# Issuing the second half of the value weights and the output weights from ScalarE's queue

### What does this kernel compute?

```python
qkv = jnp.einsum('bsd,od->bso', x, w_qkv) + b_qkv      # x: layernorm of the input
scores = jnp.einsum('bhqd,bhkd->bhqk', q, k) * scale + alibi   # causal mask
out = jnp.einsum('bhqk,bkhd->bqhd', softmax(scores), v).reshape(B, S, D)
out = jnp.einsum('bsd,od->bso', out, w_out) + b_out
x = x + layernorm(out)
h = silu((y @ w_gate.T) * s_gate) * ((y @ w_up.T) * s_up)      # y: layernorm of x
x = x + layernorm((h @ w_down.T) * s_down)
```

### Which lines change?

SyncE issues only the first half of the value weights. The four loads of the second half (512 KB each) are issued by ScalarE once it has copied the last values of the first half. The eight output weight loads (512 KB each) are issued by ScalarE, one at the end of each of its steps for heads 16 to 23, instead of by SyncE at the same head numbers of its own loop. ScalarE's copy of the last values has waited for the matmuls that the explicit waits of SyncE waited for.

```diff
-            def load_wv(half, first, last):
-
-                wait(sp, v_done, half * TT)
+            def load_wv(first, last):
+
                 for k in range(first, last):
-                    sp.dma_start(wv_raw[:, 2 * k:2 * k + 2, :], w_v[half, :, 2 * k:2 * k + 2, :]).then_inc(wv_loaded[k], 16)
+                    sp.dma_start(wv_raw[:, 2 * k:2 * k + 2, :], w_v[0, :, 2 * k:2 * k + 2, :]).then_inc(wv_loaded[k], 16)
...
             for item in range(RING):
-                if item == RING - 1:
-                    load_wv(1, 0, KC // 4)
                 load_wqk(item + RING)
                 stack(item)
...
                 if m % ITEM_STEPS == 1 and item < 2 * GROUPS:
                     stack(item)
-                    if m == 1:
-                        load_wv(1, KC // 4, KC // 2)
                     if item + RING < 2 * GROUPS:
                         load_wqk(item + RING)
-                c = m - (V2_FIRST + TT * VP // V2_STEP)
-                if 0 <= c < KC:
-
-                    sp.wait_ge(v_done, 2 * TT)
-                    sp.dma_start(wo_raw[:, c, :], w_out[:, c, :]).then_inc(wo_loaded[c], 16)
...
             values_high(0, TT - 1)
+            for k in range(KC // 2):
+                act.dma_start(wv_raw[:, 2 * k:2 * k + 2, :], w_v[1, :, 2 * k:2 * k + 2, :]).then_inc(wv_loaded[k], 16)
             queries_keys_out(2)
...
                 if 0 <= v < TT * VP and (v + V2_STEP) % VP == 0:
                     values_high(1, v // VP)
+                c = m - (V2_FIRST + TT * VP // V2_STEP)
+                if 0 <= c < KC:
+
+                    act.dma_start(wo_raw[:, c, :], w_out[:, c, :]).then_inc(wo_loaded[c], 16)
```

More of the change, by code:

```diff
@@ L290, in _ @@
             sp.dma_start(ident[:], ident_in).then_inc(ident_loaded, 16)
-            load_wv(0, 0, KC // 4)
+            load_wv(0, KC // 4)
             for t in range(1, TT):
@@ L294, in _ @@
                 if t == 1:
-                    load_wv(0, KC // 4, KC // 2)
+                    load_wv(KC // 4, KC // 2)
             for n in range(RING):
```

### What did one profiled run look like?

The page is one execution under the profiler, slowest core; times in us unless marked ns, Lnnn a source line. Parts: engine busy times, 40 slices in busy tenths (PEclk is TensorE's granted clock), DMA queues, the critical chain, the costliest instruction groups (busy, mean ns, idle before and its releaser), DMA issues.

```text
span 394.5 us, 6124 instructions; the slowest of 8 cores (380.1 to 394.5 us)
## 1 busy us (share of the span) xinstructions
PE 353.2 (90%) x2148; PEld 307.9 (78%) x2148; DVE 259.2 (66%) x469; ACT 207.9 (53%) x359; POOL 127.6 (32%) x111
## 2 busy tenths in 40 slices
PE   1699999699999999983999889799999999999980
PEld 1488888598888989772777668599999999999950
DVE  4695017377567577785478737999877777777354
ACT  1522026255563657564669726567676567654312
POOL 0838646456254555557275401400000000000002
PEclk9999999699999999997799969889999999999995
DMA  6940886747274455888475120999999787700002
GB/s 164 347 136 2 223 205 175 240 162 187 70 160 148 114 160 158 255 228 209 143 205 229 50 111 23 334 322 365 321 346 309 256 292 304 242 8 2 0 3 110
DMA packets 27132, 72.16 MB, mean 183 GB/s; under 512 B 5477, under 2 KB 10741, under 8 KB 24406
## 3 DMA queue, kind: packets, MB, share of 16 engines
q1 hardware_dynamic: 27098, 71.73, 58.7%
HBM read 64.38 MB, written 7.42 MB: 182 GB/s over the span
## 4 chain that ended last, share of the span: by engine, by line
PE 71%; DVE 9%; issue 7%; DMA 5%; ACT 4%; POOL 2%; SPq 1%; DVEq 0%; ACTq 0%; POOLq 0%
PE bank L605 22%; PE bank L432 12%; PE bank L627 10%; PE bank L408 9%; PE bank L552 5%; PE bank L533 4%; PE bank L478 3%; PE bank L525 3%; DMA wv_raw<-in_w_v 2%; DVE probs L950 2%; ACT pt_hi L719 2%; DVE bn L837 2%; DMA k_stack<-qk_dram 1%; DMA w_raw<-in_w_qk 1%; DVE o_t L965 1%
## 5 line engine op out<-in xcount | busy, mean ns | idle before, releaser
L972 DVE TENSOR_TENSOR pt_lo<-bank,pt_hi 128x256 fp32r<-128x256 f32 x64 | 35.6, 558 | 38.2 <-ACT pt_hi L719 36.6
L1096 POOL TENSOR_TENSOR rstd<-var_eps,neg_half 128x1 f32<-128x1 f32 x10 | 5.5, 550 | 162.1 <-DVE var_eps L840 162.0
L712 ACT ACTIVATE probs<-probs,neg_max 128x256 f32<-128x256 f32 x64 | 38.2, 613 | 28.4 <-DVE neg_max L950 26.4
L916 DVE TENSOR_REDUCE w_max<-gu_raw 128x1 f32<-128x1024 int32 (+1 forms) x44 | 51.9, 1184 | 0.0
L605 PE MATMUL bank<-yt_hi,gu_hi 128*128 128x256 f32 (+1 forms) x352 | 50.9, 289 | 0.7 <-ACT yt_hi L748 0.7
L605 PE MATMUL bank<-yt_lo,gu_hi 128*128 128x256 f32 (+1 forms) x352 | 50.1, 286 | 0.0
L605 PEld LDWEIGHTS bank<-yt_hi,gu_hi 128*128 128x128 f32 (+1 forms) x352 | 47.8, 195 | 2.6 <-ACT yt_hi L748 1.1
L605 PEld LDWEIGHTS bank<-yt_lo,gu_hi 128*128 128x128 f32 (+1 forms) x352 | 46.1, 193 | 0.0
L950 DVE CUSTOM_DVE_ANT_0 probs<-bank,mask 128x256 f32<-128x256 f32 x64 | 33.1, 552 | 19.4 <-PE bank L525 17.8
L736 ACT ACTIVATE gu_hi<-gu_raw 128x1024 fp32r<-128x1024 int32 (+1 forms) x44 | 44.9, 1029 | 0.0
L1125 POOL TENSOR_TENSOR w_lo<-w_raw,w_hi 128x1024 fp32r<-128x1024 f32 x16 | 38.5, 2404 | 1.3
(11 more groups left out here) (94 smaller groups left out, 718.6 us busy)
## 6 DMA issues: line engine op xcount, KB each, us to landing
gu_raw<-in_w_gu SPq DMA_DIRECT2D x21, 1024.0 KB, 8.4
wd_raw<-in_w_down SPq DMA_DIRECT2D x21, 512.0 KB, 9.6
w_raw<-in_w_qk SPq DMA_DIRECT2D x16, 512.0 KB, 6.0
k_stack<-qk_dram SPq DMA_DIRECT2D x24, 256.0 KB, 5.3
wv_raw<-in_w_v SPq DMA_DIRECT2D x8, 512.0 KB, 8.4
qk_dram<-qk_parts SPq DMA_DIRECT2D x16, 256.0 KB, 2.5
wo_raw<-in_w_out SPq DMA_DIRECT2D x8, 512.0 KB, 7.8
q_stack<-qk_dram SPq DMA_DIRECT2D x24, 128.0 KB
```

The lines of the kernel that those rows point to most:

```text
L712: nc.scalar.activation(pr, pr, ACT.Exp, bias=neg_max[:, m % 2, i:i + 1], scale=-1.0).then_inc(exp_done, 1)
L916: nc.vector.tensor_reduce(top, src, AX.XY if w < 2 else AX.X, ALU.max, apply_absolute_value=True).then_inc(seen, 1)
L972: nc.vector.tensor_tensor(pt_lo[n % 2][at], tr_bank[i][:, 0:WIDTH[i]].rearrange("p (j q) -> p j q", q=P), pt_hi[n % 2][at].bitcast(F32), A ...
```

### How long did it take before?

| | before |
|---|---|
| time, median of 3 | 392.55 us |
| time of the profiled execution | 396.29 us |
| span of its slowest core (cores: 380.1 to 394.5 us) | 394.5 us |
| TensorE busy (PE) | 353.2 us, 90% |
| VectorE busy (DVE) | 259.2 us, 66% |
| ScalarE busy (ACT) | 207.9 us, 53% |
| GpSimd busy (POOL) | 127.6 us, 32% |
| chain that ended last, by engine | PE 71%, DVE 9%, issue 7%, DMA 5%, ACT 4% |
| TensorE, 80 to 160 us | busy all 80 us, granted clock 1.00 |
| TensorE, 180 to 200 us | busy 14.28 us, granted clock 0.74 |

### Did it help?

Slower: a run takes 2.4% more time than it did.

The kernel became slower. Its ratio to the kernel before is 1.0239, 95% interval 1.0165 to 1.0312, so whether the loss is over 2% stays open. The median of four executions is 406.96 us (401.55 to 409.08) against 395.12 us for the kernel before on the same chips. Executions in which one group of four cores ran at a lower clock than the rest are left out of every ratio in this document, so 401.55 and 405.43 us are the times to compare here, and for the output weights alone, whose profiled execution was such a one, cores 4 to 7 are also given by themselves.

A forecast was written before the change was run, and what follows sets the result against it. TensorE was taken to set the pace, stopping only for late stacked keys. Terms: -5.7 (stop) - 1.2 (slow matmuls) + 1.2 (ScalarE's issues) = -5.7 us, giving 386.9 us; predicted 387 us, between 381 and 394 us.

The forecast's parts named there:

- moving the output weights out of SyncE's queue lets the stores land at once: Key store for the group of head 24: without 1 MB of output weights ahead, it lands in about 2 to 3 us.
- the stop of 5.7 us ahead of head 24: TensorE's stop at 180.3 us, waiting for stacked keys: predicted to be removed, -5.7 us.
- The 1.2 us for slow matmuls after the stop: Six matmuls after the 5.7 us stop took 2.56 us against 1.39 us when busy: predicted gain 1.2 us.
- The value weights: counted as zero: All 2 MB issued at about 50 us: first-key-stack cost and second-group gain together counted as zero.
- a slower first key stack: At the start, value weights beside the first key stack's 5.2 us transfer may cost 1 to 3 us.
- an equal gain at the second group: Second group's keys no longer meet value loads at 67 us; the 3.2 us stop may shrink by as much.
- ScalarE's issue time, 1.2 us on the path: Twelve load issues on ScalarE take about 5.5 us; because of ScalarE's slack, 1.2 us counted on the path.
- The way to the other side: Shared DMA engines double the 5.2 us stack transfer, second group equally late, ScalarE's issues eat the late gain: about 395 us.

### Why was the prediction wrong?

**What cost the time.** The weights in ScalarE's queue share the DMA engines with the stores and reloads of the stacked keys and queries, which TensorE waits for. The part that the traces show to the end is the output weights. With them alone on ScalarE the kernel took 1.0209 times the time before (1.0149 to 1.0270): the keys for the group of head 20 waited 3.46 us between store and reload instead of 1.05 us, and heads 16 to 20 took 20.2 us instead of 17.1 us (19.9 us on its cores 4 to 7). With one eighth of those bytes issued at the same eight places of ScalarE's program, and the rest on SyncE, the loss was gone (0.9973, 0.9935 to 1.0012), and with the loads four heads later the ratio was 1.0049 and the new stop stood at head 28. The value weights add the other part (1.0162, 1.0075 to 1.0249, with them alone; the intervals do not say which part is larger). In the changed kernel the first key stack took 10.8 to 13.4 us instead of 5.2 to 6.6 us over the eight cores, and TensorE began the heads 6.5 us late, of which 3.1 us were left at head 16. With the value weights alone on ScalarE it was 5.6 us, of which 1.6 us were left.

**The step that failed most: moving the output weights out of SyncE's queue lets the stores land at once.** For the keys of the group of head 24 I read a gap of 7.4 us between the store (issued at 170.97 us) and its reload (178.33 us), with two weight loads issued just ahead of it, and predicted 2 to 3 us for it once these were in another queue. With that the stop of 5.7 us ahead of head 24 was counted as gone. Over the eight cores that gap went from 6.3 us to 3.8 us on average, with 2.8 to 4.7 us on single cores, so a part of it was won. But the query store ahead of it waited 7.3 us for its reload instead of 7.0 us, the key store went out 1.5 us later after the start of head 20 (10.3 us instead of 8.8 us), and head 24 started 8.3 us after the key reload was issued instead of 6.9 us. The sum had also counted the reload itself as free. By the same rows it took 7.7 us from its issue to the start of head 24 (178.33 to 185.99 us), so with a gap of 2.5 us head 24 would have started at about 181.1 us, and not at 180.3 us. (The gap was also read a little wrong: the first pieces of the reload wait for the high part of the keys, issued at 169.89 us, and not for the low part.)

The other queue's bytes are no longer in front of the store, but they run beside it. The stop which I had counted as gone was still 4.3 us on the slowest core, and the mean length of heads 20 to 24 is 22.2 us against 21.9 us. The 1.2 us for slow matmuls after the stop was not gained either: six still took 2.56 us. Why the key store and the reload took longer was not tested; the new stop at head 20, with matmuls at half speed behind it, and the loads beside the reload are the likely reasons.

**A stop that the prediction did not have, ahead of head 20.** In SyncE's program order an output weight load could not be issued until the key reload before it had gone out, so the queue kept weights behind keys by itself. ScalarE issues one per head whatever the keys do. On core 2 of the changed kernel the loads at 151.48 and 155.42 us were issued just ahead of the key store (high part at 155.91 us, low part at 157.24 us), and another at 158.79 us before the reload went out at 160.71 us. Before the change the store had one load ahead of it, by 9 us. I looked only at the stop at head 24 and at no group that was on time. The stop ahead of head 20 is in the kernel with the output weights alone on ScalarE too, and it is the larger part of the loss late in the kernel: 3.0 us more between heads 16 and 20, and only 0.3 us more between heads 20 and 24.

**The value weights: counted as zero, 3.1 us at head 16.** I had set 1 to 3 us for a slower first key stack against an equal gain at the second group. The direction of both terms was right. The first key stack slowed down and the stop of 3.2 us at head 4 vanished. The slowing was sized at 1 to 3 us and was 6.5 us at head 0 on average. What came back was 1.5 us up to head 4 (16.5 us instead of 18.0 us) and 1.9 us from there to head 16.

**ScalarE's issue time, 1.2 us on the path.** The sum of the issues was nearly right: the four value loads took 2.59 us together and the eight output loads 0.33 us each, 5.2 us in all where I had 5.5 us. For the eight the share on the path was over-sized, as with eight smaller loads issued at the same places the ratio was 0.9973. What the four cost on the path was not measured by itself.

**The way to the other side** that the prediction named was the one that came about at the start: the first stack transfer doubled, from 5.9 to 12.4 us on core 2. But I had the second group late as well, and its stop was gone; and I had the late gain eaten by ScalarE's issues, and there was no gain. This way gave 395 us. It held nothing for head 20, so it too was under the 401.55 us of the profiled execution.

How the share comes about is seen in the kernel after, core 2, 50 to 63 us, in the view of its DMA queues (queue and kind: packets, MB, share of 16 engines):

```profile
q10 hardware_dynamic: 555, 2.04, 61.6%
q1 hardware_dynamic: 565, 1.23, 29.7%
```

q10 is ScalarE's queue, q1 SyncE's. In the stretch in which the first key stack crawls, both got nearly the same number of packets, but the weights' packets are larger (2.04 MB / 555 = 3.7 KB against 1.23 MB / 565 = 2.2 KB), and SyncE's queue got 29.7% of the engines' time. From 50 to 62 us it had 86.8% on this core in the kernel before and 26.9% in the kernel after. The Trainium skill, page "DMA: Bandwidth & Descriptors", section "Queues, rings and completion order", says that each SDMA engine round-robins between the queue rows it has work for at packet granularity; the counts here agree. The same page of the Trainium skill, section "Issuing engines are not separate DMA queues", adds that initiating DMAs on several engines "will only save the time on the sequencer it takes to initiate the DMA"; by that rule no bandwidth was to be won, and the traces come near it: from 50 to 62 us core 2 moved 225 GB/s before and 239 GB/s after, 6% more, with its first key stack at half the speed.

**What stays open.** For the first key stack the amount of bytes was ruled out: with the four loads at once on SyncE, behind the stack, the heads began at 57.2 us as before. Those loads were issued 1.3 us behind the stack and not ahead of it, so the order and the queue changed together. For the output weights the queue was not told apart from the time of issue either. They came both earlier and in another queue, and the kernel with one eighth of their bytes on ScalarE shows only that bytes are needed for the loss. The intervals are also wide: the two parts alone (1.0162 and 1.0209) add up to more than the whole (1.0239), and the traces say why in part, as a core that starts late has shorter stops afterwards. The table of head times has one execution of each kernel.

### What carries over to other kernels?

A second DMA queue gave almost no bandwidth here; it took away an order. Before bulk loads are moved out of the queue that also carries small transfers on the critical path, list which of those transfers ran ahead of the bulk loads by program order. They will share the engines from then on, and where their packets are the smaller ones, as here (2.2 KB against 3.7 KB), they get the smaller share. Check every group's transfers for slack, those too that show no wait before, and place the bulk loads by what runs beside them: here the ratio fell from 1.0209 to 1.0049 by a shift of four heads, though even so nothing was gained over the kernel before.

### What did the runs show that I had not expected?

- A late start is partly paid back. Heads 4 to 16 took 69.4 us in the runs without a stop at head 4 and 71.3 us in the kernel before, where TensorE was idle before head 4 and then worked at half clock, 1.2 of 2.4 GHz (granted clock 0.50 from 73 to 79 us on core 4, after a stop of 3.2 us). Of 6.5 us lost at head 0 only 3.1 us were left at head 16.
- Delaying the value loads until the key stack had landed still left 1.0078 (1.0027 to 1.0128). The wait to be seen in it is GpSimd's: it waits in program order, stood 9.26 us before the value weights, and held back a weight split that TensorE needed, by 4.20 us.
- An output weight load of 512 KB, issued alone, took 0.33 us from ScalarE's queue. From SyncE's it took 0.43 us in the median and 0.35 us at the least. The four value loads issued back to back took 2.59 us on ScalarE, 0.65 us each.
